# Causal attention: the blocks on the diagonal computed only from their first visible column

**Profiler page.** One profiled execution on the slowest core, in us unless ns is written; L12 is line 12 of the kernel. 1 busy time (PEld: TensorE's weight loads), 2 busy tenths in 40 slices (PEclk: granted clock), 3 DMA queues, 4 the chain that ended last, 5 costly groups with the idle time before them and its releaser, 6 DMA issues.

```text
span 8157.4 us, 84585 instructions; the slowest of 8 cores (8149.5 to 8157.4 us)
## 1 busy us (share of the span) xinstructions
PE 7463.7 (91%) x33408; PEld 3191.6 (39%) x33408; DVE 2999.5 (37%) x4256; ACT 1141.7 (14%) x1669; POOL 207.7 (3%) x275
## 2 busy tenths in 40 slices
PE   5886788978999999999999994999999999999994
PEld 2331112334444444444444442444444444444441
DVE  3226543344233432344233333343233423343223
ACT  2222344330000000000000003000000000000002
POOL 0000000000000000000000001000000000000001
PEclk8996888989999999999999996999999999999997
DMA  3112000252443434434434334344344344343433
GB/s 107 25 26 38 0 0 0 76 173 52 79 77 73 82 74 75 81 73 78 78 73 80 70 68 133 74 75 81 73 77 78 73 80 76 74 82 73 82 69 98
DMA packets 62493, 582.25 MB, mean 71 GB/s; under 512 B 16336, under 2 KB 16464, under 8 KB 23584
## 3 DMA queue, kind: packets, MB, share of 16 engines
q0 software_dynamic: 35616, 475.89, 31.4%
q1 hardware_dynamic: 24192, 92.58, 3.3%
q10 hardware_dynamic: 2304, 8.39, 0.3%
HBM read 1009.00 MB, written 41.94 MB: 129 GB/s over the span
## 4 chain that ended last, share of the span: by engine, by line
PE 87%; DVE 6%; issue 3%; ACT 2%; DMA 1%; POOL 0%; DVEq 0%; ACTq 0%; SPq 0%; POOLq 0%
PE f_ps L434 74%; PE qkv_ps L434 4%; PE l_ps L434 3%; PE av_ps L434 3%; DVE rl L482 3%; PE s_ps L434 2%; PE v_ps L434 1%; DMA x_t<-x 1%; DVE bn L530 1%; ACT qtmp L451 1%; PE wo_ps L434 1%; DVE s_ps L459 1%; DVE st L469 0%; DVE ao L459 0%; ACT ln_t L451 0%
## 5 line engine op out<-in xcount | busy, mean ns | idle before, releaser
L434 PE MATMUL f_ps<-ln2T,wsl 128*128 128x512 bf16 x18432 | 3987.0, 379 | 0.0
L434 PEld LDWEIGHTS f_ps<-ln2T,wsl 128*128 128x128 bf16 x18432 | 1804.1, 98 | 2176.7 <-issue 3.9
L434 PE MATMUL f_ps<-wsl,ysc 128*128 128x512 bf16 x9216 | 2022.3, 379 | 4.5
L469 DVE SCALAR_TENSOR_TENSOR ysc<-f_ps,bb,ysc 128x512 bf16<-128x512 f32 x576 | 432.4, 751 | 3550.2 <-PE f_ps L434 3550.2
L469 DVE SCALAR_TENSOR_TENSOR acc<-f_ps,c_sb,acc 128x512 f32<-128x512 f32 x2048 | 1537.6, 751 | 240.2 <-PE f_ps L434 13.2
L434 PEld LDWEIGHTS f_ps<-wsl,ysc 128*128 128x128 bf16 x9216 | 889.0, 98 | 1111.0 <-issue 61.2
L451 ACT ACTIVATE ysc<-f_ps,bgb 128x512 bf16<-128x512 f32 x576 | 396.8, 689 | 5392.0 <-PE f_ps L434 5391.9
L451 ACT ACTIVATE PT<-s_ps 128x1024 bf16<-128x1024 f32 x320 | 322.8, 1024 | 395.6 <-DVE s_ps L459 201.4
L459 DVE TENSOR_TENSOR s_ps<-s_ps,s_masks 128x512 f32<-128x512 f32 x256 | 165.7, 694 | 387.5 <-PE s_ps L434 387.5
L434 PE MATMUL qkv_ps<-ln1T,wslot 128*128 128x512 bf16 x1280 | 291.3, 381 | 9.3 <-DMA wslot<-wq 9.3
L434 PE MATMUL av_ps<-PT,vsb 128*128 128x512 bf16 x640 | 291.6, 456 | 0.0
(11 more groups left out here) (107 smaller groups left out, 1609.8 us busy)
## 6 DMA issues: line engine op xcount, KB each, us to landing
wsl<-rw POOLq DMA_DIRECT2D x128, 2048.0 KB, 14.9
wsl<-rg POOLq DMA_DIRECT2D x64, 2048.0 KB, 14.8
x_t<-x SPq DMA_DIRECT2D x32, 1024.0 KB, 5.9
wsl<-sw POOLq DMA_DIRECT2D x16, 2048.0 KB, 15.2
x_scratch<-ao SPq DMA_DIRECT2D x16, 1024.0 KB, 3.9
x_t<-x_scratch SPq DMA_DIRECT2D x16, 1024.0 KB, 7.2
wsl<-sg POOLq DMA_DIRECT2D x8, 2048.0 KB, 15.3
out<-ubuf SPq DMA_DIRECT2D x16, 1024.0 KB, 4.7
```

The costliest lines, as they stand in the source:

```text
L434: e.matmul(o, l, r, start=st, stop=sp),
L469: e.scalar_tensor_tensor(o, a, s, b, k0, k1),
```

**Starting point.**

| what | value |
|---|---|
| time, three runs | 8160.85, 8727.67, 8780.51 us |
| the profiled execution: its time | 8159.05 us |
| its span, slowest core | 8157.4 us |
| mean granted TensorE clock | 0.954 |
| TensorE busy | 7463.7 us (91%) |
| attention, 606 to 1520 us | 914 us |
| 606 to 771 us, about query block 0: TensorE busy, granted clock | 92.35 of 165 us, 0.68 |
| 771 to 949 us, about block 1 | 133.49 of 178 us, 0.80 |
| 949 to 1198 us, about block 2 | 199.90 of 249 us, 0.82 |
| 1198 to 1520 us, about block 3 | 266.15 of 322 us, 0.86 |
| 1520 us to the end | 6334.06 of 6637 us, 0.98 |

**Reference program.**

```python
# T = 2048, 16 query heads of 128, 4 key/value heads
att = jnp.einsum('bhgqd,bhkd->bhgqk', q, k) / scale
causal = jnp.tril(jnp.ones((t, t), dtype=bool))
att = jnp.where(causal, att, -jnp.inf)
att = softmax(att, axis=-1)
y = jnp.einsum('bhgqk,bhkd->bhgqd', att, v)
```

**Change tried.** The first visible column of key tile `kt` in query block `qb` is `_koff(qb, kt)`: 0, 128, 256 and 384 in the four diagonal tiles. Scores, exp, l and av of a diagonal tile now cover only the columns from there to 512. The mask is added only to the 128 columns that hold the diagonal. Where a pair has an offset, its exp is two instructions, one for each tile.

```diff
+        def _koff(qb, kt):
+            return max(0, (kt - qb * 4)) * 128
+
         def stexp_pair(h, qb, kn, par, ktp):
...
             for sub in range(2):
                 kt = 2 * ktp + sub
-                sph = sp[:, sub * 512:(sub + 1) * 512]
-                mm(sph, kT[:, kvh * T + kt * 128:kvh * T + (kt + 1) * 128],
-                   qslice, start=True, stop=True, tag=f"st{h}.{qb}.{kt}")
-                if kt >= qb * 4:
-                    mrel = kt - qb * 4
-                    tt(sph, sph, masks[:, mrel * 512:(mrel + 1) * 512],
-                       ALU.add, tag=f"mask{h}.{qb}.{kt}")
-            act(ptp, sp, AF.Exp, scale=SCALE, tag=f"exp{h}.{qb}.{ktp}")
+                off = _koff(qb, kt)
+                offs.append(off)
+                sph = sp[:, sub * 512 + off:(sub + 1) * 512]
+                mm(sph,
+                   kT[:, kvh * T + kt * 128:kvh * T + (kt + 1) * 128],
+                   qslice[:, off:512], start=True, stop=True,
+                   tag=f"st{h}.{qb}.{kt}")
+                if kt >= qb * 4 and off < 512:
+                    tt(sp[:, sub * 512 + off:sub * 512 + off + 128],
+                       sp[:, sub * 512 + off:sub * 512 + off + 128],
+                       masks[:, 0:128], ALU.add, tag=f"mask{h}.{qb}.{kt}")
+            if offs[0] == 0 and offs[1] == 0:
+                act(ptp, sp, AF.Exp, scale=SCALE, tag=f"exp{h}.{qb}.{ktp}")
+            else:
+                for sub in range(2):
+                    off = offs[sub]
...
+                    act(ptp[:, sub * 512 + off:(sub + 1) * 512],
+                        sp[:, sub * 512 + off:(sub + 1) * 512],
+                        AF.Exp, scale=SCALE, tag=f"exp{h}.{qb}.{ktp}.{sub}")
 
         def lav_kt(h, qb, kn, par, it, kt):
...
-            pt = PT[:, par * 8192 + kt * 512:par * 8192 + (kt + 1) * 512]
-            mm(lfull[0:1, :], ones[:, 0:1], pt, start=(kt == 0),
+            off = _koff(qb, kt)
+            if off >= 512:
+                return
+            pt = PT[:, par * 8192 + kt * 512 + off:par * 8192 + (kt + 1) * 512]
+            mm(lfull[0:1, off:512], ones[:, 0:1], pt, start=(kt == 0),
                stop=(kt == kn - 1), tag=f"l{h}.{qb}.{kt}")
-            mm(av, vsb[:, kt * 512 + kvh * 128:kt * 512 + (kvh + 1) * 128],
+            mm(av[:, off:512],
+               vsb[:, kt * 512 + kvh * 128:kt * 512 + (kvh + 1) * 128],
                pt, start=(kt == 0), stop=(kt == kn - 1),
```

More of the change, by code:

```diff
@@ L778, in stexp_pair @@
             ptp = PT[:, par * 8192 + ktp * 1024:par * 8192 + (ktp + 1) * 1024]
+            offs = []
             for sub in range(2):
                 kt = 2 * ktp + sub
-                sph = sp[:, sub * 512:(sub + 1) * 512]
-                mm(sph, kT[:, kvh * T + kt * 128:kvh * T + (kt + 1) * 128],
-                   qslice, start=True, stop=True, tag=f"st{h}.{qb}.{kt}")
-                if kt >= qb * 4:
-                    mrel = kt - qb * 4
-                    tt(sph, sph, masks[:, mrel * 512:(mrel + 1) * 512],
-                       ALU.add, tag=f"mask{h}.{qb}.{kt}")
-            act(ptp, sp, AF.Exp, scale=SCALE, tag=f"exp{h}.{qb}.{ktp}")
+                off = _koff(qb, kt)
[15 more added lines that the diff above has]
+                    if off >= 512:
+                        continue
+                    act(ptp[:, sub * 512 + off:(sub + 1) * 512],
+                        sp[:, sub * 512 + off:(sub + 1) * 512],
+                        AF.Exp, scale=SCALE, tag=f"exp{h}.{qb}.{ktp}.{sub}")
         def lav_kt(h, qb, kn, par, it, kt):
```

**Estimate beforehand.** Attention was taken as one in-order TensorE queue with one stop per unit; block 0's 30 us and blocks 1 to 3's 48 us, less a few, gave about 75 us off 8160: 8085 us, range 8050 to 8130.

**After the run.** Run time went down by 1.1%.

| | before | after |
|---|---|---|
| undisturbed executions | 8159.43 to 8160.85 us | 8070.79 to 8075.76 us |
| ratio after to before, 95% interval | | 0.9893 (0.9876 to 0.9911) |
| median of all ten | 8512.18 us | 8186.69 us |

The ratio puts the gain at 1.1%: 8160 times 0.9893 is 8073 us, 87 us less (73 to 101 by the interval). The forecast range of 8050 to 8130 us holds 8070.79 to 8075.76 us and not the median of all ten, 8186.69 us. Where no other core is named, rows are of core 0: its span is 8154.5 us before and 8069.2 us after.

The account below looks back on a forecast made before the run.

Parts of the forecast that it names:

- Block 0, net 1.9 us a unit, 30 us in all.: Attention, query block 0: mask wait saves 0.8 us, 1900 columns 1.6, about 0.5 lost to low clock; times 16 units.
- A mask falls from 0.69 us to an estimated 0.2.: VectorE's diagonal masks in attention: each shortens to 0.2 us, cutting block 0's mask wait from 1.21 to about 0.4 us.
- Blocks 1 to 3: 0.8 us of columns and 0.2 of mask wait, 48 us.: Attention, query blocks 1 to 3: savings per unit with columns at the high clock, times 48 units.
- small weight-load floors and the clock take back a few: Attention, blocks 1 to 3: a few us of the 48 us saving are lost again.
- The strongest danger: 2 to 3 us more at the low clock behind each of 64 stops, about 8200 us.: TensorE in attention: shorter bursts prolong 1.2 GHz, and half the rate lost there costs about what the columns give.
- ScalarE hides.: Attention's exp on ScalarE: the extra instructions from splitting diagonal pairs hide, adding no time.

**Why the prediction came out as it did.**

The time fell by 87 us, 8160 to 8073, where 75 us were forecast (8085). Block 0 gave 29 us where 30 were forecast, and blocks 1 to 3 gave 58 where 48 less "a few" were. **The main cause** of the gain is that the change shortens at once both things for which the reciprocal at each unit's end waits: TensorE's columns on the diagonal and VectorE's masks. A unit has 2304 columns less to stream (768 in each of scores, l and av), and each of its masks is 0.4 us shorter. Attention shrank from 898.6 to 811.9 us, 86.7 less. With narrow masks alone it shrank by 13 us, with short columns but whole masks by 25, and with both by 87. About 49 us exist only when both are short. Some 17 of the 87 us (9 to 20) come by way of the clock: with the reciprocal replaced by a short copy of the sums in both kernels, so that TensorE stops for about 0.3 us in blocks 1 to 3 and 1.1 to 1.9 in block 0, the change was worth only 70 us of attention (67 to 78).

- *Block 0, net 1.9 us a unit, 30 us in all.* A steady unit took 10.24 us before and 8.38 after, 1.86 less; the block shrank by 29.0 us. The forecast that the shorter burst never reaches the high clock held: the granted clock fell from 0.67 to 0.56, where 0.5 is the low level, and from 643 to 714 us it stayed at 0.5.
- *A mask falls from 0.69 us to an estimated 0.2.* It took 0.295, and the two masks ahead of the reciprocal in block 0 hold it 0.52 us, not 0.4. The estimate was a tenth of a microsecond a unit too low.
- *Blocks 1 to 3: 0.8 us of columns and 0.2 of mask wait, 48 us.* With the copy in place of the reciprocal, at a granted clock of 0.97 to 1.00, the change was worth 46 to 50 us in these blocks, 0.91 us in a steady unit, so at equal clock the two together were sized right. Split in two terms they were misleading: the masks were called worth 0.2 us a unit, because the reciprocal had lagged l by little. That lag is what the masks cost while l is just as late. With short columns and whole masks the reciprocal came 0.76 us behind l instead of 0.10, and attention was 62 us longer than with both. The sum came near only because the change does both.
- **The step that failed: "small weight-load floors and the clock take back a few".** The clock gave instead of taking. In blocks 1 to 3 the granted clock rose, 0.79 to 0.81, 0.83 to 0.86 and 0.86 to 0.88, and they saved 57.7 us, 8 to 12 more than with the stops nearly gone. In block 3 TensorE had spent 3.4 and 5.7 us in turn at 1.2 GHz behind its stops, and after the change about 3.4 in most units, although the stops stayed at 3.0 us. The prediction gave no reason for the sign of this term: the burst of blocks 1 to 3 is long enough to reach the high clock either way, and what changed is how soon. The forecast stayed near because this miss, some 12 us in blocks 1 to 3, is small beside the other terms.
- *The strongest danger: 2 to 3 us more at the low clock behind each of 64 stops, about 8200 us.* A change of this size was there, but of the opposite sign, in every other unit of block 3 (5.7 to 3.4 us). Its price was also put too high: half of 2 to 3 us, 64 times, is 64 to 96 us, and with the 78 us of the other terms that gives about 8150 to 8180 us, not 8200. In block 0 the fear was not idle: with the masks alone narrowed, the wait ahead of the reciprocal shrank by 0.7 us a unit there and the unit still took 10.2 us, as TensorE stayed longer at the low clock.
- *ScalarE hides.* With the split exp put back to one instruction a pair, attention took 812.7 us against 811.9.

On the clock, the Trainium skill's page "TensorE: Matmul & The Clock Gate", section "What's actually happening", says that the default state is throttled and that activity releases the throttle. The trace agrees: in block 3 before, TensorE worked without a break behind a 2.96 us stop, and its l matmuls took 0.58 us until a later one took 0.38; with the stops cut to about 0.3 us the granted clock was 0.97 to 1.00 in blocks 1 to 3.

Open remains why 3.4 and 5.7 us alternate before and not after; no run tells what sets the moments at which the clock falls and rises. How large the clock's share is at other unit lengths was not tried.

**What to carry to other kernels.**

When a step starts behind two queues that finish almost together, the lag of the later one is not what it costs: shorten one and the other takes its place, here 13 and 25 us alone and 87 together. Ask what each would hold back if the other were gone. And where an engine stops for microseconds in every unit, a fixed saving ahead of the stop may be doubled or swallowed by the clock, so compare whole units, several in a row, not one.

**What the runs showed of the hardware.**

- The time at 1.2 GHz behind stops of equal length (2.96 us) was 3.4 us in one unit and 5.7 in the next, in a steady alternation over block 3 of the kernel before. With units 0.9 us shorter at equal clock, the longer of the two became the shorter in most units, 2.3 us less, out of proportion to what had changed.
- The fall of the clock need not show in the stop that goes before it: in block 3 after the change TensorE came out of a 3.00 us stop at the high clock (512 columns of l in 0.38 us), worked for 0.6 to 0.9 us, and only then fell to 0.58 us for the same matmul.
- An fp32 mask added in PSUM took 0.694 us over 512 columns and 0.295 over 128: 1.04 ns a column and a fixed 0.16 us, from those two. The Trainium skill's page "VectorE: DVE Perf Modes", section "The TRN2 errata — SBUF-src ops pay a fixed extra latency per instruction", gives (N+151)/0.96 ns for an fp32 `tensor_tensor` add; the estimate worked out from it for 128 columns is 291 ns, and the trace agrees with 295.
- Removing 3.33 us reciprocals on a single partition and their stops was worth 275 us of 8160 in the kernel before (7885.66 us with a 0.67 us copy instead): 64 times 2.66 us is 170, and the remaining 105 us are put down to the clock, which rose from 0.79 to 0.86 in blocks 1 to 3 to 0.99 to 1.00. That is three times what the change under study gave.
